# Moving the LayerNorm apply from ScalarE to GpSimd, and adding c·uo by matmul instead of by VectorE

### What is the reference?

```python
x = L0_attn_x                                  # (16, 2048, 1024) f32
x = x + layernorm(attn(layernorm(x)))          # causal attention, 16 heads of 64
x = x + layernorm(ffn(layernorm(x)))
# layernorm(x) = (x - mean) / sqrt(var + 1e-5), over the last axis
# ffn: a recurrence over the 16 batch entries as time, then
#   c = sigmoid(xt@wf.T + c@uf.T + bf) * c + sigmoid(xt@wi.T + ...) * tanh(xt@wc.T + ...)
#   h = tanh(x @ wo.T + c_final @ uo.T + bo)
```

### What does the change do?

In `emit_ln_tile_bf` two ScalarE instructions (the product of mean and scale, and the scaled copy to bf16) become one GpSimd instruction with two operations. In the last loop VectorE's addition of `cuo` in PSUM becomes four matmuls per iteration with an identity, ahead of x·wo in the same accumulation; the tanh now waits for the matmuls, and for VectorE's earlier reading of its output buffer.

```diff
@@ emit_ln_tile_bf
-    b2 = B["sq1"][par4]
-    P.wait("scalar", "ve_rs")
-    P.op("scalar", lambda sc, b2=b2: sc.activation(
-        b2[:], nm[:], AF.Identity, scale=rs[:, 0:1]), inc="se")
-    P.wait("scalar", "se")
-    P.wait("scalar", "te_T", max(P.v("te_T") - 1, 0))
-    P.op("scalar", lambda sc, lt=lt, b2=b2: sc.activation(
-        lt, xt, AF.Identity, bias=b2[:, 0:1], scale=rs[:, 0:1]),
+    P.wait("gpsimd", "ve_rs")
+    P.wait("gpsimd", "te_T", max(P.v("te_T") - 1, 0))
+    P.op("gpsimd", lambda g, lt=lt: g.tensor_scalar(
+        lt, xt, nm[:, 0:1], rs[:, 0:1], ALU.add, ALU.mult),
         inc="gp_lnapply")
@@ emit_ffn, the last loop
             P.wait("tensor", "se_h", max(P.v("se_h") - (1 - st), 0))
+            for j in range(2):
+                P.op("tensor", lambda t_, j=j, st=st, po=po: t_.matmul(
+                    PB[:, po + 512 * j:po + 512 * (j + 1)],
+                    B["identb"][:],
+                    B["cuo"][:, 1024 * st + 512 * j:1024 * st + 512 * (j + 1)],
+                    start=True, stop=False, skip_group_check=True))
             for ic in range(8):
...
-                             start=(ic == 0), stop=(ic == 7),
+                             start=False, stop=(ic == 7),
...
-            P.wait("vector", "te_xwo", P.v("te_xwo") - (1 - st))
-            P.op("vector", lambda v, st=st, po=po: v.tensor_add(
-                PB[:, po:po + 1024], PB[:, po:po + 1024],
-                B["cuo"][:, 1024 * st:1024 * (st + 1)]), inc="ve_ph")
-        for st in range(2):
-            po = 1024 * st
-            P.wait("scalar", "ve_ph", P.v("ve_ph") - (1 - st))
+            P.wait("scalar", "te_xwo", P.v("te_xwo") - (1 - st))
+            P.wait("scalar", "ve_oc", max(P.v("ve_oc") - (1 - st), 0))
             P.op("scalar", lambda s, po=po, st=st: s.activation(
                 hhs[st], PB[:, po:po + 1024], AF.Tanh), inc="se_h")
```

### What did one profiled run look like?

The page is one execution under the profiler, slowest core; times in us unless marked ns, Lnnn a source line. Parts: engine busy times, 40 slices in busy tenths (PEclk is TensorE's granted clock), DMA queues, the critical chain, the costliest instruction groups (busy, mean ns, idle before and its releaser), DMA issues.

```text
span 6942.6 us, 85909 instructions; the slowest of 8 cores (6919.4 to 6942.6 us)
## 1 busy us (share of the span) xinstructions
PE 4455.1 (64%) x31972; PEld 2767.1 (40%) x31972; DVE 2212.9 (32%) x4162; ACT 1825.1 (26%) x3178; POOL 143.0 (2%) x111
## 2 busy tenths in 40 slices
PE   2857567574848575675748485756753332899954
PEld 1434243333434343433334343424331111788821
DVE  2232323232232323232322323232322223233378
ACT  3232332415142323324151423233220001222210
POOL 2000000000000000000000000000000001000012
PEclk9868777686868787786868687877865555999977
DMA  5010101101010101011010101010102123000034
GB/s 103 1 58 1 58 22 37 44 15 58 1 58 1 58 1 58 23 36 46 13 58 1 58 1 58 1 58 23 36 22 73 67 96 125 25 13 13 10 131 160
DMA packets 95075, 299.19 MB, mean 43 GB/s; under 512 B 14800, under 2 KB 14800, under 8 KB 94672
## 3 DMA queue, kind: packets, MB, share of 16 engines
q1 hardware_dynamic: 90000, 285.30, 12.5%
q0 software_dynamic: 4672, 8.39, 0.8%
HBM read 268.49 MB, written 33.55 MB: 44 GB/s over the span
## 4 chain that ended last, share of the span: by engine, by line
PE 55%; DVE 13%; ACT 13%; issue 10%; DMA 6%; POOL 1%; SPq 1%; ACTq 0%; DVEq 0%; POOLq 0%
PE PA L449 13%; PE PB L466 13%; PE PB L781 5%; PE PB L527 5%; PE PB L770 4%; ACT ex L563 3%; PE PB L492 3%; PE PA L543 3%; ACT x_ L319 3%; PE PA L660 2%; ACT lt L319 2%; PE PA L328 2%; PE PB L328 2%; DVE of L595 2%; PE PA L607 1%
## 5 line engine op out<-in xcount | busy, mean ns | idle before, releaser
L563 ACT ACTIVATE ex<-PA 128x1024 bf16<-128x1024 f32 (+15 forms) x1024 | 622.6, 624 | 2681.4 <-PE PA L553 2638.8
L449 PE MATMUL PA<-lnf,wk_sb 128*128 128x512 bf16 x4096 | 921.5, 389 | 36.4 <-ACT of L339 36.4
L466 PE MATMUL PB<-wv_sb,lnf 128*128 128x512 bf16 x4096 | 886.7, 379 | 0.0
L449 PEld LDWEIGHTS PA<-lnf,wk_sb 128*128 128x128 bf16 x4096 | 407.9, 100 | 546.4 <-issue 86.9
L527 PE MATMUL PB<-ex,va 128*65 128x256 bf16 (+15 forms) x4096 | 481.1, 242 | 212.3 <-ACT ex L563 134.2
L466 PEld LDWEIGHTS PB<-wv_sb,lnf 128*128 128x128 bf16 x4096 | 400.8, 98 | 483.3
L456 DVE CAST kf<-PA 128x512 bf16<-128x512 f32 x512 | 354.2, 692 | 689.5 <-PE PA L449 689.5
L543 PE MATMUL PA<-qf,kf 128*128 128x256 bf16 (+15 forms) x4096 | 511.0, 254 | 21.7 <-DVE qf L503 21.7
L474 DVE CAST va<-PB 128x1024 bf16<-128x1024 f32 x256 | 314.1, 1227 | 578.5 <-PE PB L466 578.5
L588 DVE CAST rb<-PB 64x1024 bf16<-64x1024 f32 x64 | 77.9, 1217 | 1157.5 <-PE PB L581 1157.5
L328 PE MATMUL PA<-identb,lt 128*128 128x128 bf16 x640 | 81.0, 306 | 529.6 <-ACT lt L319 450.3
(11 more groups left out here) (117 smaller groups left out, 4941.3 us busy)
## 6 DMA issues: line engine op xcount, KB each, us to landing
xt<-xg SPq DMA_DIRECT2D x128, 512.0 KB, 3.9
xt<-xm SPq DMA_DIRECT2D x96, 512.0 KB, 4.6
ex<-xg SPq DMA_DIRECT2D x64, 512.0 KB, 3.7
of<-xg SPq DMA_DIRECT2D x64, 512.0 KB, 3.9
va<-alns SPq DMA_DIRECT2D x64, 256.0 KB, 5.4
va<-ln2s SPq DMA_DIRECT2D x32, 512.0 KB, 4.3
alns<-ex SPq DMA_DIRECT2D x32, 256.0 KB, 2.0
ln2s<-va SPq DMA_DIRECT2D x16, 512.0 KB, 3.0
```

The source lines that it names most:

```text
L449: P.op("tensor", lambda t, dmc=dmc, hp=hp, g4=g4, po=po: t.matmul(PA[:, po:po + 512], wk[:, 1024 * dmc + 128 * hp: 1024 * dmc + 128 * (hp ...
L466: P.op("tensor", lambda t, dmc=dmc, kt=kt, hf=hf, po=po: t.matmul(PB[:, po + 512 * hf: po + 512 * (hf + 1)], lnf[:, 2048 * dmc + 128 * kt: ...
L563: P.op("scalar", lambda s, vs=vs, slot=slot, idx=idx: s.activation(sub3(ex, 1024 * (idx % 2) + vs, [256, 4], [1, 256 - vs]), sub3(PA, slot ...
```

### What were the times without the change?

| what | before |
| --- | --- |
| time, median of 3 runs | 6945.2 us (6944.17 to 7069.96) |
| the profiled execution, its time / span of its slowest core | 6944.17 / 6942.6 us |
| busy: PE, VectorE, ScalarE, GpSimd | 4455.1, 2212.9, 1825.1, 143.0 us |
| LayerNorm stage of one batch entry, 705 to 786 us: PE, VectorE, ScalarE, GpSimd busy | 18.21, 29.70, 51.25, 0.00 us |
| granted clock, DMA share, DMA rate in that stage | 0.50, 0.38, 117 GB/s |
| ScalarE copy of the transposes out of PSUM (L339), mean | 1012 ns |
| ScalarE log (L306), exp (L309), mean | 281, 203 ns |
| load of one tile, issue to landing, median | 3.9 us |

### What did the forecast say?

The prediction took a serial loop through ScalarE to bound the LayerNorm stage, and VectorE the last loop. Sum: 6945 - 350 (LayerNorm tiles) - 10 (own rows) - 38 (last loop), about 6550 us, range 6440 to 6670.

### What happened to the run time?

Faster: a run takes 6.0% less time than it did.

The changed kernel takes 6554.2 us at the median of 12 runs (6517.28 to 6925.21), before 6945.2 us. In some runs of either kernel the cores of one die ran at a lower TensorE clock and were some per cent longer; the ratio leaves those out: 0.9403, with a 95% interval of 0.938 to 0.9426. That is about 415 us less. The profiled execution took 6524.39 us, with a span of 6522.8 us.

The account below looks back on a forecast made before the run.

Parts of the forecast that it names:

- a serial loop through ScalarE sets the pace, not ScalarE's amount of work: LayerNorm stage: product, apply, transposes, copy out of PSUM, next product follow serially, 3.95 us per tile; TensorE idles behind.
- GpSimd's apply takes no longer than ScalarE's: LayerNorm stage: priced at 1.193 us from GpSimd's same operation with f32 output, now overlapping with ScalarE's copy.
- the way to a slower kernel: LayerNorm stage: GpSimd beside VectorE's statistics takes about 4.5 us per apply; about 7040 us, chance 0.03 slower by over 2%.
- 350 us, from 2.5 us per tile: LayerNorm stage: saving of 1.45 us per tile over 15 tiles and 16 batch entries, about 350 us.
- the loop over two tiles: LayerNorm stage after the change: apply, handover, transposes, copy, log and exp, about 4.25 us, or 2.1 per tile.
- the four buffers: LayerNorm stage loads: each buffer held through load, statistics and apply, about 8.5 us, some 2.1 us per tile.
- the tiles of own rows: Two tiles of own rows, expected to give about 10 us.
- the last loop, 38 us: Last loop: VectorE sets the pace at 18.9 us per iteration; its 2.4 us of additions leave, 16 x 2.4, about 38 us.

### Why was the prediction right?

The forecast was 6550 us with a range of 6440 to 6670; the median measured is 6554.2 us, and by the ratio it is about 0.9403 x 6940 = 6526 us. The mechanism held. That the sum came as close as it did is in part luck: one term was too small by about 40 us, another too large by 11, and a loss of about 10 to 14 us was not seen.

**The main cause.** The first LayerNorm runs in 2.23 us per tile and not in 3.85. With the apply on GpSimd alone, and nothing changed in the last loop, the kernel took 0.9426 of the time before; the whole change took 0.9403. So about 400 of 415 us come from there. The cause is that the apply no longer stands in one order with ScalarE's copy, as the next step shows.

**The step "a serial loop through ScalarE sets the pace, not ScalarE's amount of work" held.** ScalarE was busy 51.32 of 81.80 us in the stage. Its copy out of PSUM waited for the transposes of the tile behind it, which waited for that tile's apply, which stood ahead of the copy on the same engine; the next apply stood behind it. One line of ScalarE's timeline before shows it: the copy reads its tile in PA, and what ended the wait before it are the transposes of the next tile, into PB.

```profile
722.05 1.01 ACT L339 COPY lnf<-PA 128x1024 bf16<-128x1024 bf16 x1 [0.88 <-PE PB L328]
```

Two runs take this apart. With that one wait altered, so that the copy waits for its own tile alone, and all work left on ScalarE, the spacing fell from 3.85 to 2.94 us and the kernel took 0.9697 of the time before. With the apply on GpSimd but made to wait for the copy, the spacing was 3.69 us and the ratio 0.9972. Moving the apply off ScalarE but keeping it in the loop brings little; leaving it on ScalarE but opening the loop brings more than half. The rest, 2.94 to 2.23 us, is ScalarE's work: once the loop was open its five instructions ran back to back at 2.96 us per tile, and only with less work on ScalarE could it fall further. The change did both at once.

**The step "GpSimd's apply takes no longer than ScalarE's" held.** ScalarE's apply took 1239 ns and GpSimd's 1193 to 1197 ns, beside VectorE's statistics. The price had come from a GpSimd instruction that ran with VectorE waiting, and the way to a slower kernel (4.5 us per apply beside a busy VectorE, for which no row was named) did not arise; the statistics stayed at 0.69 us as well. The Trainium skill's GPSIMD Engine Reference, section Specifications, says that GpSimd shares its SBUF interfaces with VectorE, and that the contention is with VectorE instructions in a 2-port mode or with two SBUF inputs. The traces agree on both sides: statistics with one input lost nothing here, and the last loop shows the other case, below.

**The term "350 us, from 2.5 us per tile" was too small.** It put about 0.4 us on top of the 2.1 us that the loop over two tiles and the four buffers both gave, for loads at a higher rate. The loads landed in 4.7 to 4.8 us in place of 3.7 to 3.9, about 0.9 us later, which over four buffers would be 0.2 us per tile; the spacing was 2.23 us. With eight buffers it was 2.13 us, so the loads did limit, but only by 0.1 us. The pace before was also taken from one tile, 3.95 us, where the median is 3.85. So the stage brought 1.62 x 15 x 16 = 389 us where 350 were forecast; the tiles of own rows brought about 12 us, forecast 10. From the first apply of all to the last K projection of all, nothing of this was given back: the rest of a batch entry took 250.9 us before and after.

**The term "the last loop, 38 us" came out as 27, because a wait between VectorE and GpSimd was left out of it.** VectorE's additions left the loop, the tanh ran beside VectorE, and VectorE still set the pace, as forecast: on core 3 it waited for another engine only once, at the start of the loop. The stage went from 318.8 to 291.9 us on core 3. Its first iteration, in which GpSimd adds nothing, shows the saving by itself: between two starts of VectorE's statistics there are 6653.39 - 6636.31 = 17.08 us before,

```profile
6636.31 0.69 DVE L269 BATCH_NORM_STATS2 bnb<-PA 128x6 f32<-128x512 f32 x1
...
6653.39 0.70 DVE L269 BATCH_NORM_STATS2 bnb<-PA 128x6 f32<-128x512 f32 x1
```

and 6253.97 - 6239.68 = 14.29 us after, 2.8 us less.

```profile
6239.68 0.70 DVE L269 BATCH_NORM_STATS2 bnb<-PA 128x6 f32<-128x512 f32 x1 [7.20 <-ACT PA L875]
...
6253.97 0.69 DVE L269 BATCH_NORM_STATS2 bnb<-PA 128x6 f32<-128x512 f32 x1
```

Over 15 iterations the mean fell only from 18.99 to 17.51 us, 1.5 us. In the later ones GpSimd adds two tiles while VectorE runs, and VectorE's instructions with two inputs in SBUF then take up to 2 us longer (the last section has the lines). What they took beyond their usual time (0.16 us for 128 x 1, 1.23 us for 128 x 1024) sums up, over the last loop, to 35.0 us before and 48.5 us after on core 3; the mean of eight cores is 34.5 and 46.4 us. The loop's gain of 26.5 us, the same mean, and these 11.9 us together are the 38 us of the forecast. This is a sum from the traces; no run moved GpSimd's additions.

**A loss ahead of the last loop was not seen.** The weight transposes and the second LayerNorm, whose code is the same, became longer, and from the last K projection to the last loop the changed kernel takes 4 to 14 us more (8 to 14 on cores 0 to 3, 10 in the mean of eight). With the addition by matmul alone the kernel gained only 6 to 15 us (6929.97 against 6935.82 to 6944.58 us). The cause of this loss stays open. On core 3 the balance is 407.5 us gained up to the last K projection, 13.9 us lost from there to the last loop, 26.9 us gained in it, 420.5 us in the span.

### What carries over to other kernels?

Where one engine is under two thirds busy in a stage, and the chain of waits still goes through it at every step, suspect a loop rather than a load, as here: look for the instruction that stands in program order ahead of the next step and waits for something newer than it needs. A wait on a counter's present value, taken when a deferred step is finally issued, is such a place; here one changed value was worth 235 us. Moving work to an idle engine pays when it takes the step out of that order, and a run that moves the work but keeps the wait tells the two apart. When work leaves an engine, what is left can meet another engine's work at other times: here that cost about 12 of 38 us in the last loop.

### What did the runs show of the hardware that was not expected?

A VectorE instruction of 128 x 1 elements with two SBUF inputs takes 0.16 us alone and about 2 us while GpSimd adds two 128 x 1024 tiles, as the changed kernel's timeline of the last loop shows (start, length, engine, line):

```profile
6335.86 0.16 DVE L252 TENSOR_TENSOR rs<-rs,sq 128x1 f32<-128x1 f32 x1
...
6336.27 4.21 POOL L893 TENSOR_TENSOR xt<-xt,va 128x1024 f32<-128x1024 f32 x2 [11.37 <-DMA xt<-xm]
...
6336.38 2.03 DVE L257 TENSOR_TENSOR sq<-sq,rs 128x1 f32<-128x1 f32 x1
6338.52 1.98 DVE L250 TENSOR_TENSOR rs<-sq 128x1 f32<-128x1 f32 x1
```

The two stalls, 2.03 and 1.98 us, cover GpSimd's two instructions of 2.1 us one by one. They add (2.03 - 0.16) + (1.98 - 0.16) = 3.7 us to VectorE's work in this iteration. In the kernel before, the two engines meet too, but for less; an iteration of its last loop, on core 3:

```profile
6869.87 4.20 POOL L896 TENSOR_TENSOR xt<-xt,va 128x1024 f32<-128x1024 f32 x2 [14.18 <-DMA xt<-xm]
...
6871.51 0.50 DVE L250 TENSOR_TENSOR rs<-sq 128x1 f32<-128x1 f32 x1
...
6872.11 1.98 DVE L252 TENSOR_TENSOR rs<-rs,sq 128x1 f32<-128x1 f32 x1
```

That is (0.50 - 0.16) + (1.98 - 0.16) = 2.2 us. From 6869.87 to 6871.51 us VectorE ran instructions with one input, among them four of 128 x 1 elements, which kept their 0.14 to 0.15 us.

The second finding has no explanation here. The transposing of the FFN's weights has the same instructions in all kernels, far from the changed lines, and took 483 to 484 us before and with the apply on GpSimd alone, but 487 to 493 us in the changed kernel and with the added matmuls alone, on cores 0 to 3 of each. TensorE waits there for the loads of the weights. On core 3 these land in 4.3 to 4.5 us in the kernels with the added matmuls, and in 4.1 to 4.2 us without them; on core 0 in 4.1 to 4.5 and 4.0 to 4.3 us. What the length or layout of the program has to do with the landing of a load was not tested.
